# An AdaLN block on eight cores: another order of the first tile's FFN, broadcast loads placed apart, and the last W2 group by output quarters

## What was changed

In tile 0 the preparation of the router and U weights is cut in pieces, and the next tile's attention is laid between them; W2 groups 1, 2 and 3 stand later or are split among other work on TensorE, and VectorE and ScalarE follow the new order. The gamma row goes to another buffer and is loaded after the third tile's x. The four broadcast loads stand in four places (tile 6 groups 2 and 3, tile 7 group 0, tile 8 group 2) where three stood in tile 6 group 1 and one in tile 8 group 1. In the last tile, W2 group 3 and the V product are done for one quarter of the output after the other; each is finished and stored by itself, from SyncE's queue. The diff, cut to its core (waits that follow the new order are left out, and so are the new preparation functions of VectorE and ScalarE, which hold the old function's lines in pieces):

```diff
-    gambc = tmp[:]
+    gambc = h2k.ap().bitcast(F32).rearrange("p a b -> p (a b)")
     rbr = hls[0:1, 0, :]
-    junk = qsb.ap().bitcast(BF16)
+    junk = hls.ap().bitcast(BF16)[:, 0, :]
...
-                if w == 1 and t == TPB - 2:
+                if w == 2 and t == TPB - 2:
                     sp.wait_ge(S["rows_d"], 32)
                     sp.wait_ge(S["rows_e"], 32)
                     bc_load(sp, 1, 0, "bcga_d")
+                if w == 3 and t == TPB - 2:
                     bc_load(sp, 1, 1, "bcsb_d")
+                if w == 0 and t == TPB - 1:
                     bc_load(sp, 1, 2, "bccb_d")
-                if w == 1 and t == TPB:
+                if w == 2 and t == TPB:
                     sp.wait_ge(S["x3_c"], 2 * TPB)
                     bc_load(sp, 1, 3, "bcgb_d")
                 if w == 3 and 0 < t and t + 2 < NT:
...
+        for q in range(4):
+            b, t0 = tok(NT - 1, q // 2)
+            cols = slice(512 * (q % 2), 512 * (q % 2) + 512)
+            sp.wait_ge(S["last_c"], q + 1)
+            sp.dma_start(out=oh[b, t0:t0 + 128, cols], in_=xs[:, slot(NT - 1, q // 2), cols]).then_inc(S["last_d"], 16)
         for s in range(6):
-            sp.wait_ge(S[f"x_out{s}"], 16 * ((2 * NT - s + 5) // 6))
+            sp.wait_ge(S[f"x_out{s}"], 16 * ((2 * NT - 2 - s + 5) // 6))
+        sp.wait_ge(S["last_d"], 64)
...
         pool.dma_start(out=vg.ap().rearrange("p k d -> p (k d)"), in_=vh[:]).then_inc(S["v_d"], 16)
+        x_load(pool, 2)
+        pool.wait_ge(S["xn_c"], 3)
         pool.dma_start(out=gambc, in_=AP(gamh, 0, [[0, 128], [1, E]])).then_inc(S["gam_d"], 16)
-        x_load(pool, 2)
         for l in range(4, 16):
             w2_cast_load(pool, l)
         for t in range(1, NT):
             out_store(pool, t - 1)
             if t + 2 < NT:
                 x_load(pool, t + 2)
-        out_store(pool, NT - 1)
...
-            pe_w2(pe, t, 3)
-            pe_dyn(pe, t)
+                pe_w2(pe, t, 3)
+                pe_dyn(pe, t)
+            else:
+                pe_last(pe, t)
...
-        pe_prep(pe)
+        pe_lat(pe, 1)
+        pe_prep_router(pe)
+        pe_syn(pe, 1)
+        pe_prep_mean(pe)
+        pe_ws(pe, 1)
+        pe_prep_usq(pe, 0, 4)
+        pe_conv(pe, 1, 0)
+        pe_prep_usq(pe, 4, 8)
         pe_w2(pe, 0, 1)
+        pe_conv(pe, 1, 1)
+        for p in range(12, 16):
+            pe_w1(pe, 0, p)
         pe_route(pe, 0, 0)
-        pe_w1(pe, 0, 12)
+        pe_w2(pe, 0, 2)
         pe_route(pe, 0, 1)
-        pe_w1(pe, 0, 13)
-        pe_lat(pe, 1)
-        pe_w1(pe, 0, 14)
-        pe_syn(pe, 1)
-        pe_w1(pe, 0, 15)
-        pe_ws(pe, 1)
-        pe_conv(pe, 1, 0)
-        pe_w2(pe, 0, 2)
-        pe_conv(pe, 1, 1)
+        pe_h2(pe, 1)
+        pe_route(pe, 1, 0)
+        pe_h1(pe, 2)
+        pe_w2(pe, 0, 3, (0, 2))
         pe.wait_ge(S["z_c"], 2)
-        pe.wait_ge(S["gelu"], 16)
+        pe.wait_ge(S["h1_c"], 6)
         for g in range(2):
             for c in range(4):
                 mm = pe.transpose(tpb[2][:, 4 * g + c, :], zk[:, g, 128 * c:128 * (c + 1)], idb[:])
         mm.then_inc(S["zk_mm"], 1)
-        pe_h1(pe, 2)
-        pe_w2(pe, 0, 3)
-        pe_h2(pe, 1)
-        pe_route(pe, 1, 0)
+        pe_w2(pe, 0, 3, (2, 4))
         pe_route(pe, 1, 1)
         pe_dyn(pe, 0)
...
-    def pe_prep(pe):
+    def pe_prep_router(pe):
         pe.wait_ge(S["rw_d"], 16)
         pe.wait_ge(S["lnb_d"], 16)
         pe.wait_ge(S["rb_d"], 16)
-        pe.wait_ge(S["h1_c"], 4)
+        pe.wait_ge(S["gelu"], 11)
         for c in range(8):
-            pe.matmul(bA, lnbc[:, c:c + 1].to_broadcast([128, 128]), wgc[:, c, :], start=(c == 0), stop=False)
-        pe.matmul(bA, onef[0:1, :], rbr, start=False, stop=True).then_inc(S["cnr_mm"], 1)
+            pe.matmul(bC, lnbc[:, c:c + 1].to_broadcast([128, 128]), wgc[:, c, :], start=(c == 0), stop=False)
+        pe.matmul(bC, onef[0:1, :], rbr, start=False, stop=True).then_inc(S["cnr_mm"], 1)
+
+    def pe_prep_mean(pe):
+        pe.wait_ge(S["gelu"], 12)
         for c in range(8):
             pe.wait_ge(S["wg_c"], c + 1)
-            mm = pe.matmul(bB, oneb[:], wgc[:, c, :], start=(c == 0), stop=(c == 7))
+            mm = pe.matmul(bD, oneb[:], wgc[:, c, :], start=(c == 0), stop=(c == 7))
         mm.then_inc(S["mean_mm"], 1)
+
+    def pe_prep_usq(pe, c0, c1):
         pe.wait_ge(S["cnr_c"], 1)
-        for c in range(8):
+        for c in range(c0, c1):
             pe.wait_ge(S["usq"], c + 1)
-            pe.matmul(bA, onef[:], rsb[:, c % 2, :], start=(c == 0), stop=(c == 7)).then_inc(S["usq_mm"], 1)
+            pe.matmul(bC, onef[:], rsb[:, c % 2, :], start=(c == 0), stop=(c == 7)).then_inc(S["usq_mm"], 1)
...
-    def pe_w2(pe, t, w):
+    def pe_w2(pe, t, w, part=(0, 4)):
         if w == 0 and t:
             pe.wait_ge(S["x3m_c"], 2 * t)
         elif w == 0:
             pe.wait_ge(S["bcgb_c"], 2)
             pe.wait_ge(S["row_gb"], 1)
         pe.wait_ge(S["gelu"], 16 * t + 4 * w + 4)
-        for i in range(4):
+        for i in range(*part):
             k = 16 * t + 4 * w + i
             if t == 0:
                 pe.wait_ge(S[f"w2c{k % 4}"], 16 * (k // 4 + 1))
...
                                        w2r[:, k % 4, j, 512 * h:512 * (h + 1)],
                                        start=(w == 0 and i == 0 and j == 0), stop=False)
             mm.then_inc(S["w2_free"], 1)
+
+    def pe_last(pe, t):
+        pe.wait_ge(S["gelu"], 16 * t + 16)
+        for i in range(4):
+            pe.wait_ge(S[f"w2_d{i}"], 16 * (4 * t))
+        for g in range(2):
+            pe.wait_ge(S[f"zt{g}"], 16 * t)
+            for h in range(2):
+                for i in range(8):
+                    pe.matmul(bout[g][h], hid[:, 1, i, 128 * g:128 * (g + 1)], w2r[:, i // 2, i % 2, 512 * h:512 * (h + 1)],
+                              start=False, stop=False)
+                for k in range(4):
+                    mm = pe.matmul(bout[g][h], zt[:, k, 128 * g:128 * (g + 1)], vg[:, k, 512 * h:512 * (h + 1)],
+                                   start=False, stop=(k == 3))
+                mm.then_inc(S["last_mm"], 1)
...
-        v_x3(v, NT - 1, 0)
-        v_x3(v, NT - 1, 1)
+        v_last(v, NT - 1)
 
     def v_first(v):
         v_norm1(v, 1)
-        v_prep(v)
         v_uv(v, 1)
+        v_bits(v, 1)
+        v_prep_router(v)
+        v_syn(v, 1)
+        v_corr(v, 1)
+        v_prep_mean(v)
+        v_x2(v, 1, 0)
+        v_prep_unorm(v)
         v_norm1(v, 2)
+        v_prep_scale(v)
+        v_x2(v, 1, 1)
+        v_h2k(v, 1)
         v_clip(v, 0, 0)
         v_clip(v, 0, 1)
-        v_bits(v, 1)
-        v_syn(v, 1)
-        v_corr(v, 1)
+        v_h2stats(v, 1)
         v_top(v, 0)
         v.drain()
         v_z(v, 0)
-        v_x2(v, 1, 0)
-        v_x2(v, 1, 1)
-        v_h2(v, 1)
+        v.drain()
         v_clip(v, 1, 0)
         v_uv(v, 2)
         v_clip(v, 1, 1)
...
+    def v_last(v, t):
+        for q in range(4):
+            g, cols = q // 2, slice(512 * (q % 2), 512 * (q % 2) + 512)
+            x = xs[:, slot(t, g), cols]
+            v.wait_ge(S["last_mm"], q + 1)
+            v.tensor_tensor(tmp[:, cols], bout[g][q % 2], bcg[:, 1, cols], ALU.mult)
+            v.drain()
+            v.tensor_tensor(x, x, tmp[:, cols], ALU.add).then_inc(S["last_c"], 1)
...
-        a_prep(act)
+        a_prep_usq(act, 0, 2)
+        act.wait_ge(S["mean_mm"], 1)
+        act.activation(hls[:, 1, :], bD, AF.Copy, scale=1.0 / E).then_inc(S["mean_c"], 1)
+        a_prep_usq(act, 2, 6)
+        a_qcopy(act, 1, 0)
+        a_prep_usq(act, 6, 8)
+        a_prep_norms(act)
+        a_qcopy(act, 1, 1)
+        for p in range(12, 16):
+            a_gelu(act, 0, p)
         a_hlcopy(act, 0, 0)
-        a_gelu(act, 0, 12)
         a_hlcopy(act, 0, 1)
-        for p in range(13, 16):
-            a_gelu(act, 0, p)
+        a_h2(act, 1)
         a_route(act, 0)
-        a_qcopy(act, 1, 0)
-        a_qcopy(act, 1, 1)
+        a_hlcopy(act, 1, 0)
+        a_h1(act, 2)
         act.wait_ge(S["zk_mm"], 1)
         act.activation(zt.ap().rearrange("p c (g i) -> p g c i", g=2), tpb[2].rearrange("p (g c) i -> p g c i", g=2),
                        AF.Copy).then_inc(S["zt_c"], 1)
-        a_h1(act, 2)
-        a_h2(act, 1)
-        a_hlcopy(act, 1, 0)
         a_hlcopy(act, 1, 1)
         a_route(act, 1)
```

More of the change, by code:

```diff
@@ L139, in build_nc @@
     st6 = A("st6", [128, 2, 2, 6], F32)
-    mv = A("mv", [128, 3, 2, 2], F32)
-    rst = A("rst", [128, 3, 2], F32)
+    mv = A("mv", [128, 4, 2, 2], F32)
+    rst = A("rst", [128, 4, 2], F32)
     nw = A("nw", [128, 3, 8], F32)
@@ L198, in build_nc @@
         "h2_c h2t0 h2t1 r_mm u_mm clip_c hl_c alpha sum_c th_c z_c zt0 zt1 "
-        "w1_mm gelu out_mm x3m_c x3_c"
+        "w1_mm gelu out_mm x3m_c x3_c last_mm last_c last_d"
     ).split()
@@ L430, in pe_h1 @@
                 pe.wait_ge(S["h2t_c"], 2)
-            if t == 2 and g == 1:
-                pe.wait_ge(S["zt_c"], 1)
```

(63 more changed lines are left out.)

## The program it belongs to

```python
mod = (_silu(c) @ wmod).reshape(16, 6, 1, -1)
sa, ca, ga, sb, cb, gb = (mod[:, k] for k in range(6))   # ga, gb: sign kept, magnitude at least 0.25
h = _layernorm(x) * (1 + ca) + sa
x1 = ifft(fft(h) * filt).real             # filt from one fractal dimension of h
bits = (x1 @ W_el + b_el > 0)             # 24 bits, golay-corrected
x = x + ga * (x1 + corrected @ W_le + b_le)
h = _layernorm(x) * (1 + cb) + sb
r = clip(_layernorm(h, ln_g, ln_b) @ router_W.T + router_b, -10, 10)
phi, idx = top_k(softplus(r), 8)
Z = phi / (sum(phi) + 1e-6) * tanh(sum(phi))
dyn = ((h . unit(raw_U)[idx]) * Z) @ unit(raw_V)[idx] * gamma
x = x + gb * (gelu(h @ W1.T) @ W2.T + dyn)    # W1: 4096 x 1024, W2: 1024 x 4096
```

## Where the time went without the edit

| what | value |
|---|---|
| time, median of 3 | 1375.54 us (1374.59 to 1376.89) |
| profiled execution, its own time | 1373.11 us |
| its span, slowest core (cores 1364.6 to 1372.0) | 1372.0 us |
| TensorE (PE) busy | 1298.8 us, 95% of the span |
| VectorE / ScalarE busy | 761.7 / 313.6 us |
| PE waits for `w2r` loads of the bf16 copy, after 275 us | 12.8 us in two waits, the longer 10.2 us |
| PE waits for `w2r` loads of the float32 W2 (tile 0), to 260 us | 22.8 us in nine waits, the longest 8.6 us |
| load of one `w2r` buffer on SyncE's queue, issue to landing (median) | 4.7 us |
| store of one output half tile, issue to landing (median) | 2.9 us |
| PE's last matmul ends (start 1360.94, length 3.62) | 1364.6 us |

### Profiler output for the unedited kernel

The page is one execution under the profiler, slowest core; times in us unless marked ns, Lnnn a source line. Parts: engine busy times, 40 slices in busy tenths (PEclk is TensorE's granted clock), DMA queues, the critical chain, the costliest instruction groups (busy, mean ns, idle before and its releaser), DMA issues.

```text
span 1372.0 us, 21702 instructions; the slowest of 8 cores (1364.6 to 1372.0 us)
## 1 busy us (share of the span) xinstructions
PE 1298.8 (95%) x7789; PEld 745.6 (54%) x7789; DVE 761.7 (56%) x1747; ACT 313.6 (23%) x465; POOL 51.6 (4%) x100
## 2 busy tenths in 40 slices
PE   7998758899999999999979999999999999999997
PEld 1222524365656666666636565666666565656574
DVE  2527155766565757575636656574756666556421
ACT  1211242321312121313112131313121212222220
POOL 1011001000000000000000000000000000000000
PEclk9988999999999999999989999999999999999999
DMA  9899997557566564547584655646464656472534
GB/s 288 296 229 200 205 208 170 162 131 204 142 167 180 145 171 140 177 141 195 102 231 131 185 161 142 173 141 191 138 188 119 194 123 209 129 215 101 182 123 148
DMA packets 128955, 235.87 MB, mean 172 GB/s; under 512 B 80355, under 2 KB 80663, under 8 KB 124370
## 3 DMA queue, kind: packets, MB, share of 16 engines
q1 hardware_dynamic: 114416, 179.68, 45.1%
q0 software_dynamic: 13536, 54.21, 17.2%
q10 hardware_dynamic: 898, 0.59, 0.3%
HBM read 211.05 MB, written 25.24 MB: 172 GB/s over the span
## 4 chain that ended last, share of the span: by engine, by line
PE 84%; DVE 6%; DMA 5%; DVEq 1%; issue 1%; ACT 1%; SPq 0%; ACTq 0%; POOL 0%; POOLq 0%
PE ps L638 30%; PE ps L658 30%; PE ps L530 5%; PE ps L673 4%; PE ps L616 4%; PE ps L619 4%; DMA vg<-V 3%; PE ps L590 2%; PE ps L587 2%; DMA w2r<-w2bf_scr 2%; PE ps L562 1%; DVE st L745 1%; DVE h2k L825 1%; DVE tmp L823 1%; PE ps L588 1%
## 5 line engine op out<-in xcount | busy, mean ns | idle before, releaser
L658 PE MATMUL ps<-w2r,hid 128*128 128x512 bf16 x2048 | 459.5, 382 | 35.6 <-DMA w2r<-W2T 22.8
L638 PE MATMUL ps<-h2t,w1t 128*128 128x256 bf16 x4096 | 463.7, 274 | 1.3 <-ACT h2t L1103 1.3
L638 PEld LDWEIGHTS ps<-h2t,w1t 128*128 128x128 bf16 x4096 | 397.2, 98 | 62.7 <-issue 8.6
L658 PEld LDWEIGHTS ps<-w2r,hid 128*128 128x128 bf16 x2048 | 199.4, 98 | 280.8 <-issue 53.0
L1221 ACT ACTIVATE hid<-ps 128x512 bf16<-128x512 f32 x256 | 152.8, 597 | 411.1 <-PE ps L638 411.0
L798 DVE TENSOR_TENSOR tmp<-ps,qsb 128x512 f32<-128x512 f32 x32 | 22.1, 691 | 169.4 <-ACT qsb L1197 169.3
L772 DVE TENSOR_SCALAR h1t<-h1t,sacol 128x256 bf16<-128x256 bf16 x128 | 34.2, 340 | 125.7 <-DMA h1t<-xnb 123.5
L745 DVE BATCH_NORM_STATS2 st<-xs 128x6 f32<-128x512 f32 x128 | 79.1, 681 | 13.4 <-DMA xs<-x 9.2
L874 DVE TENSOR_TENSOR tmp<-ps,bcg 128x512 f32<-128x512 f32 x64 | 41.2, 686 | 55.8 <-PE ps L673 53.0
L1203 ACT ACTIVATE hls<-ps 128x512 f32<-128x512 f32 x32 | 19.1, 597 | 223.6 <-PE ps L619 223.6
L616 PE MATMUL ps<-wgc,h2t 128*128 128x512 bf16 x256 | 61.5, 384 | 4.0 <-DVE rsb L837 2.4
(11 more groups left out here) (207 smaller groups left out, 887.8 us busy)
## 6 DMA issues: line engine op xcount, KB each, us to landing
w2r<-w2bf_scr SPq DMA_DIRECT2D x240, 512.0 KB, 4.7
xs<-x POOLq DMA_DIRECT2D x32, 512.0 KB, 6.7
out<-xs POOLq DMA_DIRECT2D x32, 512.0 KB, 2.9
w2r<-wmod SPq DMA_DIRECT2D x12, 1024.0 KB, 8.3
xs<-wmod SPq DMA_DIRECT2D x12, 1024.0 KB, 9.6
w1t<-W1T POOLq DMA_DIRECT2D x8, 1024.0 KB, 46.2
w2r<-W2T POOLq DMA_DIRECT2D x16, 512.0 KB, 17.7
w2bf_scr<-w2r SPq DMA_DIRECT2D x16, 512.0 KB, 8.7
```

Of the source, the lines that this page charges most:

```text
L638: mm = pe.matmul(psap[:, 2 + p % 2, T * j:T * (j + 1)], w1t[:, grp, c, o:o + 128], h2t[:, t % 2, c, :], start=(c == 0), stop=(c == 7))
L658: mm = pe.matmul(bout[g][h], hid[:, w % 2, 2 * i + j, 128 * g:128 * (g + 1)], w2r[:, k % 4, j, 512 * h:512 * (h + 1)], start=(w == 0 and i ...
```

## Timing with the edit

New time over old: 0.9832, so faster.

| what | before | after |
|---|---|---|
| time, median | 1375.07 us (1373.41 to 1376.89, 4 runs) | 1352.03 us (1351.81 to 1352.21, 4 runs) |
| profiled execution, its own time | 1373.11 us | 1352.19 us |
| its span, slowest core | 1372.0 us | 1351.1 us |
| its spans, mean of the 8 cores | 1368.3 us | 1348.4 us |

The ratio is 0.9832, with a 95% interval of 0.9815 to 0.9849: 23.0 us faster by the medians, 20.9 us between the two profiled executions.

The account below looks back on a forecast made before the run. TensorE was taken as busy for 95% of the span, so gains could come only where it waits. The terms 14 + 13 - 0.5 = 26.5 us gave 1349 us, between 1339 and 1360 us.

Parts of the forecast that it names:

- The first step: Tile 0: the next tile's attention fills TensorE's wait for float32 W2, leaving some 45 us instead of about 63; 14 us gained.
- the idle time left: Tile 0: VectorE's longer chain and the last W2 buffers should give back some 4 us of the gain.
- The second step: Tiles 6 and 8: broadcast loads ahead of W2 buffers cost about 16 us; placing them apart gains 13 us.
- The slack in front of group 3: Broadcast loads placed apart each have a group's slack, but those in group 2 still precede group 3's buffers; 13 of 16 gained.
- The third step: Last tile: quarters need all four last buffers first, some 3 us waiting; shorter tail returns about 2.5 us; 0.5 us lost.
- The tail behind the last matmul: End of the last tile: finishing by quarters shortens it, returning about 2.5 us.
- VectorE's longer chain: Tile 0 rival: U and V scaled before x2 and h2 delay routers and z transposes 30 us; 1379 us; slower 0.04.

## Looking back

### Why the prediction was right, and where its terms were off

The prediction was 1349 us (1339 to 1360), faster with a chance of 0.92; 1352.03 us were measured, against 1375.07 us before. The direction and two of the three mechanisms held. The main cause of the gain is two kinds of waits of TensorE that were taken away, nearly equal in size: with the new order of tile 0 alone the kernel took 1362.55 us, with the broadcast loads apart alone 1362.14 us, against 1374.5 us for the kernel before in the same runs. The third part, the end by quarters, works against them: with the old end put back the changed kernel took 1347.9 us. The parts add up by stretches, on the mean of the cores: 11.5 us in tile 0 and 11.1 us in the middle for each part alone, less 3.3 us at the end, are 19.3 us, against 19.9 us between the spans of the kernel before and the changed one.

The first step was that in tile 0 TensorE waits for the float32 W2, that the next tile's attention can be done in that wait, and that 14 us come of it. The mechanism is as predicted. The eighth W2 buffer came at 206.33 us before and at 205.81 us after, so the stream of loads kept its pace. What stood behind it before, put at about 63 us in the prediction, was in part idle time: from there to the next tile TensorE was busy for 53.5 of 64.3 us before and for 46.7 of 53.5 us after. So 6.9 us of the gain is work moved ahead, 3.9 us is idle time that went, and 0.5 us is the buffer itself. The work left was predicted as some 45 us and is 45.1 us (from 205.81 to 259.28 us, less 6.6 us of idle time and the eighth buffer's own 1.7 us). The term that was mis-sized is the idle time left: 4 us were allowed, 6.6 us are there (waits of 1.07, 1.99 and 3.56 us). The longest of them ends with a copy on ScalarE that stands behind the routing of the first tile and so behind VectorE's chain of h2 statistics, top 8 and z. The next tile began 11.3 us earlier on the slowest core and 11.9 us earlier on the mean of the cores.

The second step was that the four broadcast loads hold up the W2 loads behind them on the same queue, that they cost 16 us, and that 13 us of these can be won. On the slowest core of the profile 14.5 us were won, on the mean of the cores 11.6 us. The mechanism held: tile 6 fell from 84.44 to 72.77 us. The size of the loss was read on one core, whose tile 8 took 77.1 us: there a wait of 2.55 us was followed by matmuls at a granted clock of 0.50, and the group took 8.68 us instead of 7.07. The other seven cores, with waits of at most 1.7 us and no fall of the clock, had 72.8 to 74.8 us, and the mean loss of all tiles was 12.6 us, of which 1.0 us is left. The slack in front of group 3, where 3 us were expected to be lost, is enough for one load. It is not enough for three: with all three moved together behind the loads of group 2, tile 6 still lost 5.5 us, with a wait of 5.17 us at group 3 instead of 10.21 us at group 2. The Trainium skill, page "DMA: Bandwidth & Descriptors", section "Queues, rings and completion order", says that on each DMA engine the descriptors of one issuing engine are consumed in ring order; by that rule what stands behind the broadcast loads in a ring is begun after them. The trace agrees: the wait came at the group whose loads were issued next, and in tile 6 before those landed from 696.66 us on, behind the third broadcast load at 695.39 us.

The third step is the one that failed in size: some 3 us of waiting for the last W2 buffer against 2.5 us won by a shorter tail, so 0.5 us lost. Measured on the slowest core it is 5.0 us lost (144.36 instead of 139.33 us from the start of tile 14 to the end), on the mean of the cores 3.5 us. The wait is 5.70 us (4.3 to 5.7 us on the eight cores) and not 3, since the four buffers can be loaded only as group 2 gives them back and the new order wants them all before its first matmul. The trace before had this size: the prediction took 29.83 us for the issue of the last four loads, but that row holds ten loads. The last one was issued at 1354.22 us, when group 2 was done, and landed at 1358.61 us, 4.4 us later; the old order did the matmuls of the three buffers ahead of it meanwhile, the new one has nothing to do. A term was missing altogether: behind the wait the granted clock of TensorE is 0.50, the 1.2 GHz level, and with the first quarter in 5.1 us instead of 2.6, and the second in 3.1, the last group and the V product take 13.5 us instead of 10.5. The tail behind the last matmul became 3.7 us shorter (7.4 us before, 3.7 after), more than the 2.5 us predicted. So 5.7 + 3.0 - 3.7 = 5.0 us. The trace before had shown this price too: W2 group 2 of tiles 6 and 8 took 8.36 and 8.68 us behind their waits of 10.21 and 2.55 us, where a group without a wait takes 7.07 us. Two runs show both terms. With the V products put ahead of the wait, TensorE waited 1.40 us and stayed at full clock, and the stretch from tile 14 to the end fell from 142.9 to 137.0 us; with the wait filled by matmuls whose result is not used, the first quarter went at full clock and the stretch fell to 141.3 us. The Trainium skill, page "TensorE: Matmul & The Clock Gate", section "HAM oscillation — how this bites in real kernels", says that a wait for data between two bursts of matmuls can leave the second one at the lower clock; the trace agrees, with 0.50 behind the wait of 5.70 us.

The sum by the traces of the slowest core is 11.3 + 14.5 - 5.0 = 20.8 us, the difference of the two profiled spans. Against the 26.5 us forecast, 2.7 us are missing in tile 0 and 4.5 us at the end; the broadcast loads gave 1.5 us more than the 13 us forecast, and that is luck, since on the mean of the cores they gave 11.6 us. The medians differ by 23.0 us; the profiled execution of before, at 1373.11 us, was the fastest of its series (1373.41 to 1376.89 us for the others). What makes the executions of the kernel before differ was not tried. The forecast that VectorE's longer chain might delay everything by 30 us did not come about: its share is within the 6.6 us of idle time above.

### What to carry to other kernels

Where a stream of loads sets the pace, look for the work that stands behind the last load and does not need it: moving that work into earlier waits gains time though the stream stays as it is. On a queue that feeds the busiest engine, place each extra load right behind a group of the regular ones, and one at a time. Before an order is changed so that the output is finished in parts, count which inputs the first part needs at once: here it needed all four last buffers, and work that needs none of them, put in front, turned the loss into a gain.

### What the runs showed of the hardware that was not expected

A wait of 5.70 us on TensorE cost more than itself: the 12 matmuls behind it went at a granted clock of 0.50, in 5.1 us instead of 2.6, while behind a wait of 1.40 us, after 3.62 us of V products, no matmul was slowed. A wait of 2.55 us in tile 8 of the kernel before had the same effect. With the wait of 5.7 us filled by matmuls whose result is not used, the clock stayed at 1.00.

Broadcast loads of 512 KB, each from one row of 4 KB read 128 times, took longer one behind another than plain loads of the same size: in tile 6 before, the second and the third landed 2.9 to 5.5 us behind the one ahead of them, over the eight cores, and the W2 loads behind them 1.2 to 1.9 us apart. Alone, behind four W2 loads, one landed 1.1 to 3.0 us behind the last of these. Why was not tried.

And the start of tile 1 varies by several us from core to core without any change to tile 0: 268.5 to 273.5 us on the cores of one execution of the kernel before, which hides differences of 2 us in the time of the slowest core.
